# Loading the experts' results behind the node gathers, the record table in two pieces, and bias rows from PSUM

## The edit

Seven things change. The first piece of edges has 56 columns in place of 112. The records come back in two DMAs, columns 0 to 55 and the rest, each with its own semaphore, and the index conversion is split likewise. AG is zeroed by ScalarE, in five parts during the MLP, in place of one memset of VectorE behind it. The two bias rows are copied to PSUM bank 7 and added from there. Pieces 4 and 5 of the second graph's exponentials stand one expert earlier on ScalarE. The loads of the experts' results wait until the 25 node gathers have landed. The carries are loaded from ScalarE's queue in place of SyncE's.

```diff
--- before.py
+++ after.py
@@ -19,9 +19,10 @@
 E1, C1 = 50000, 392
 FULL1, REST1 = E1 // C1, E1 % C1
 CH = 2 * ((P * C1 + T * (2 * P - 1)) // (2 * P))
+BACK = (slice(0, 56), slice(56, CH))
 TURNS = CH // 16
 BATCH, BATCH2 = 14, 16
-STARTS = ((0, 8 * BATCH), (8 * BATCH, C1))
+STARTS = ((0, 4 * BATCH), (4 * BATCH, C1))
 E2, C2 = 32768, 256
 BASE, DIGITS = 15, 3
 HEADS, DH, KR = 8, 32, 4
@@ -323,7 +324,7 @@
 
         (consts, padded, x_in, src_padded, src_in, dst_in, weight_in, recs_filled, edges2_in, recs_zeroed, bd_zeroed, weights_in, signs,
          vec_step, stats_ready, root_ready, cnt_ready, pre_ready, pos1_ready, wxt_ready, wxt_out, wc_ready,
-         wc_out, hh_ready, xr_ready, tp_done, t_out, proj_done, proj_out, sup_ready, mlp_in, recs_back,
+         wc_out, hh_ready, xr_ready, tp_done, t_out, proj_done, proj_out, sup_ready, mlp_in, ag_zeroed,
          kmax_in, kmax_out, exp_go, exp_done, kv_done, kv_out, qc_ready, qt_done, qt_out, at_done, at_out,
          n2_ready, tp2_done, t2_out, hp_done, hid_out, op_done, fx_added, bias_added, op_added, perm_ready, perm_used, place_ready, pick_ready, hist_ready, hist_used,
          sorted2_ready, edge_in, idx2_ready, ends_ready, begins_ready, begin_out, begin_in, chunks_ready, sw_ready, seg_done,
@@ -333,7 +334,7 @@
             sem(n) for n in (
                 "consts padded x_in src_padded src_in dst_in weight_in recs_filled edges2_in recs_zeroed bd_zeroed weights_in signs "
                 "vec_step stats_ready root_ready cnt_ready pre_ready pos1_ready wxt_ready wxt_out wc_ready "
-                "wc_out hh_ready xr_ready tp_done t_out proj_done proj_out sup_ready mlp_in recs_back "
+                "wc_out hh_ready xr_ready tp_done t_out proj_done proj_out sup_ready mlp_in ag_zeroed "
                 "kmax_in kmax_out exp_go exp_done kv_done kv_out qc_ready qt_done qt_out at_done at_out "
                 "n2_ready tp2_done t2_out hp_done hid_out op_done fx_added bias_added op_added perm_ready perm_used place_ready pick_ready hist_ready hist_used "
                 "sorted2_ready edge_in idx2_ready ends_ready begins_ready begin_out begin_in chunks_ready sw_ready seg_done "
@@ -344,6 +345,7 @@
         y_out = [sem(f"y_out{i}") for i in range(4)]
         y_in = [sem(f"y_in{g}") for g in range(KEPT)]
         scattered = [sem(f"scattered{h}") for h in range(2)]
+        recs_back = [sem(f"recs_back{i}") for i in range(2)]
         slot = [sem(f"slot{i}") for i in range(16)]
         rows2_in = [sem(f"rows2_in{h}") for h in range(2)]
         N_CONSTS = 11
@@ -424,7 +426,8 @@
 
             for h in range(2):
                 sp.wait_ge(scattered[h], 16 * C1 // 2)
-            sp.dma_start(REC[:, 0:CH, :], recs.rearrange("(p c) f -> p c f", p=P)).then_inc(recs_back, 16)
+            for some, landed in zip(BACK, recs_back):
+                sp.dma_start(REC[:, some, :], recs.rearrange("(p c) f -> p c f", p=P)[:, some, :]).then_inc(landed, 16)
 
             sp.wait_ge(sorted2_ready, 1)
             sp.dma_start(dedge[1:P, 0:1], DSTS[0:P - 1, C2 - 1:C2]).then_inc(edge_in, 16)
@@ -458,12 +461,12 @@
             for s in range(4):
                 sp.wait_ge(y_out[s], 16 + 16 * 2 * KEPT)
             sp.wait_ge(eo_out, 2 + 8 * GROUPS + NE)
+            sp.wait_ge(nodes_in, 16 * T)
             for g in (2, 3, 4):
                 load_y(sp, g)
             sp.wait_ge(sums_out, 16 * len(PIECES))
             load_y(sp, 0)
-            sp.wait_ge(corr_out, 16)
-            sp.dma_start(carried, corr[0:NP, :].rearrange("(t p) f -> p t f", p=P)).then_inc(corr_in, 16)
+            sp.wait_ge(corr_ready, 1)
             load_y(sp, 1)
 
             for i, g in enumerate(ORDER):
@@ -537,6 +540,8 @@
             for j in range(CH):
                 if j >= 16:
                     gp.wait_ge(seg_done, j - 15)
+                if j == BACK[1].start:
+                    gp.wait_ge(chunks_ready, 2)
                 gp.indirect_dma_start(ROWS[j % 16], None, table1, at_index(POSI, j)).then_inc(slot[j % 16], 16)
 
 
@@ -645,9 +650,14 @@
                                    bias=fb1[:, m:m + 1], scale=1.0).then_inc(hid_out, 1)
                 ahead()
             groups_ahead(act, turned2, gelu)
-
-            act.wait_ge(recs_back, 16)
-            act.activation(POSI[:, :], REC[:, 0:CH, 0], ACT.Copy).then_inc(chunks_ready, 1)
+            for n in range(PARTS_N):
+                act.wait_ge(fx_added, PART * n + PART)
+                act.activation(AG[:, PART * n:PART * n + PART, :].rearrange("p t d -> p (t d)").rearrange("p (a b) -> p a b", b=P),
+                               ones[:, :].unsqueeze(1).to_broadcast([P, PART * KT, P]), ACT.Copy, scale=0.0).then_inc(ag_zeroed, 1)
+
+            for part, some in enumerate(BACK):
+                act.wait_ge(recs_back[part], 16)
+                act.activation(POSI[:, some], REC[:, some, 0], ACT.Copy).then_inc(chunks_ready, 1)
 
             def weigh(j):
                 act.wait_ge(pick_ready, j // BUNCH + 1)
@@ -729,10 +739,12 @@
             for g in range(1, GROUPS - 1):
                 moe(g, 4)
                 piece(g - 1)
-            moe(GROUPS - 1, 4, {1: 4, 2: 5, 3: 6})
+            moe(GROUPS - 1, 4, {0: 4, 1: 5, 3: 6})
             moe(GROUPS, 1)
             act.wait_ge(carry_go, 4)
             act.activation(weight, weight, ACT.Exp, scale=-1.0).then_inc(esc_done, 1)
+            act.wait_ge(corr_out, 16)
+            act.dma_start(carried, corr[0:NP, :].rearrange("(t p) f -> p t f", p=P)).then_inc(corr_in, 16)
             for merge in range(2):
                 act.wait_ge(node_go, merge + 1)
                 act.activation(nexp, nexp, ACT.Exp).then_inc(node_done, 1)
@@ -1227,7 +1239,9 @@
             v(red(K0q, q4, AX.X, ALU.add))
             v(ve.reciprocal(K0[:, 0:T * HEADS], K0[:, 0:T * HEADS]))
             tt(q4, q4, K0q.unsqueeze(3).to_broadcast([P, T, HEADS, KR]), ALU.mult).then_inc(exp_go, 1)
-            v(tt(XN[:, :, :], XN[:, :, :], rowv[:, 0, :].unsqueeze(1).to_broadcast([P, T, D]), ALU.add))
+            bias_row = B[7][:, 192:192 + D]
+            v(cp(bias_row, rowv[:, 0, :]))
+            v(tt(XN[:, :, :], XN[:, :, :], bias_row.unsqueeze(1).to_broadcast([P, T, D]), ALU.add))
 
             ve.wait_ge(kv_done, 1)
             v(ve.reciprocal(small[0:QN, 128:129], B[0][0:QN, 0:1]))
@@ -1360,7 +1374,7 @@
                 for j in range(tiles):
                     t = 4 * g + j
                     ve.wait_ge(fx_added, t + 1)
-                    tt(X[:, t, :], X[:, t, :], rowv[:, 1, :], ALU.add).then_inc(bias_added, 1)
+                    tt(X[:, t, :], X[:, t, :], bias_row, ALU.add).then_inc(bias_added, 1)
                 for j in range(tiles):
                     t = 4 * g + j
                     if tiles == 4:
@@ -1371,10 +1385,11 @@
 
             at_once(digits(0))
             at_once(ranks(0))
+            v(cp(bias_row, rowv[:, 1, :]))
             groups_ahead(ve, center2, mlp_added)
             ve.wait_ge(op_added, 2 + T)
             moved(0)
-            v(ve.memset(AG, 0.0))
+            ve.wait_ge(ag_zeroed, PARTS_N)
 
 
             def pick(b):
@@ -1454,10 +1469,12 @@
 
             v(cp(numbers, iota[:, 0:P].unsqueeze(2).to_broadcast([P, P, BUNCH])))
             v(cp(B[4][:, :], cut(RR, 6912, 512)))
-            ve.wait_ge(recs_back, 16)
-            v(cp(lo16, REC[:, 0:CH, 1]))
+            ve.wait_ge(recs_back[0], 16)
+            v(cp(lo16[:, BACK[0]], REC[:, BACK[0], 1]))
             pick(0)
             pick(1)
+            ve.wait_ge(recs_back[1], 16)
+            v(cp(lo16[:, BACK[1]], REC[:, BACK[1], 1]))
             for j in range(CH):
                 if j % BUNCH == 4 and j + 12 < CH:
                     pick((j + 12) // BUNCH)
```

## The computation

```python
# N = 3125 nodes, D = 256; 50000 edges (src, dst, weight); 32768 edges for the second graph
xn = layernorm(x)
# 1. graph sum over 50000 edges, then a batch norm and tanh
agg = segment_sum(edge_weight[:, None] * (xn @ hamilton(w))[dst], src, N)
gnn = tanh(batchnorm(agg))
# 2. attention over slices and an MLP (both with a bias row: bo, then b2)
fx  = attn(layernorm(xn)) + bo + xn
mix = gelu(layernorm(fx) @ W1 + b1) @ W2 + b2 + fx
x = x + gnn + mix
# 3. graph attention gives 4 gates for each node; two of four experts are mixed
h = layernorm(x) @ W_gat
alpha = softmax of leaky_relu(a_src[src] + a_dst[dst]) over the edges of each dst
gates = softmax of the top 2 of layernorm(segment_sum(h[src] * alpha, dst) + b_gat)
x = x + sum_e gates[e] * (gelu(layernorm(x) @ W1[e] + b1[e]) @ W2[e] + b2[e])
```

## Baseline

| | before |
|---|---|
| median of 3 runs | 1702.32 us |
| the profiled execution, its own time | 1709.15 us |
| its span | 1707.4 us |
| mean granted TensorE clock | 0.87 |
| PE busy | 1277.6 us (75%) |
| DVE busy | 1130.8 us (66%) |
| ACT busy | 507.6 us (30%) |
| POOL busy | 1134.4 us (66%) |
| L530, 392 scatters: busy, first to last start | 399.0 us, 48.1 to 569.3 us |
| L540, 440 gathers: busy, first to last start | 425.1 us, 577.0 to 1135.0 us |
| L563, 25 gathers of nodes: first to last start | 1584.6 to 1617.8 us |

### One profiled run, no edit

How to read it: one execution, slowest core, us unless ns; L and a number is a source line. 1 busy time by engine, 2 the same in 40 slices (tenths; PEclk the granted TensorE clock), 3 DMA queues, 4 the chain that set the end, 5 groups by cost and what they waited for, 6 DMA issues and landing times.

```text
span 1707.4 us, 19212 instructions
## 1 busy us (share of the span) xinstructions
PE 1277.6 (75%) x4677; PEld 786.5 (46%) x4677; DVE 1130.8 (66%) x3533; ACT 507.6 (30%) x986; POOL 1134.4 (66%) x1166
## 2 busy tenths in 40 slices
PE   0007892899999388777777788893899999999428
PEld 0006641455556144444444444562756666666413
DVE  7985548888897689999789999767501102223268
ACT  0004420211122244444344434323332333333210
POOL 2677777777777677777777777740577777775500
PEclk9999965899999579999779999756599999999655
DMA  5001300000000233333333333372012121221632
GB/s 156 8 2 33 105 2 2 2 3 2 2 2 3 69 102 104 104 106 103 104 105 103 103 104 106 105 85 82 9 35 60 47 73 35 61 61 35 178 95 68
DMA packets 97746, 109.33 MB, mean 64 GB/s; under 512 B 41558, under 2 KB 81012, under 8 KB 97652
## 3 DMA queue, kind: packets, MB, share of 16 engines
q0 software_dynamic: 43520, 62.08, 15.9%
q1 hardware_dynamic: 44204, 41.79, 7.7%
q10 hardware_dynamic: 9928, 4.38, 1.0%
HBM read 85.14 MB, written 23.03 MB: 63 GB/s over the span
## 4 chain that ended last, share of the span: by engine, by line
PE 54%; DVE 22%; DMA 8%; issue 5%; ACT 4%; POOL 4%; DVEq 2%; SPq 1%; ACTq 0%; POOLq 0%
PE bank L975 10%; PE bank L964 9%; PE bank L910 9%; DMA RT<-table,POSI 7%; PE bank L882 5%; PE bank L872 5%; PE bank L891 4%; POOL RT L540 2%; ACT RT L654 2%; DVE X L1750 2%; DVE RR L1339 2%; PE bank L850 2%; PE bank L814 2%; DVE RR L1338 1%; PE bank L812 1%
## 5 line engine op out<-in xcount | busy, mean ns | idle before, releaser
L540 POOL DMA_INDIRECT RT<-table,POSI x440 | 425.1, 966 | 140.6 <-PE bank L910 72.9
L530 POOL DMA_INDIRECT recs<-RS,POSI x392 | 399.0, 1018 | 160.4 <-issue 123.2
L910 PE MATMUL bank<-RT 128*128 128x256 f32 x880 | 333.2, 470 | 113.7 <-ACT RT L654 60.3
L654 ACT ACTIVATE RT<-RR,RS 128x128 f32<-128x128 f16 x440 | 230.0, 525 | 330.9 <-PE bank L910 326.5
L554 POOL DMA_INDIRECT RR<-table,SRCSI x256 | 249.1, 973 | 81.7 <-issue 81.7
L910 PEld LDWEIGHTS bank<-RT 128*128 128x128 f32 x880 | 164.8, 220 | 243.5 <-ACT RT L654 149.9
L1338 DVE TENSOR_SCALAR RR<-iota,K,VAL 128x256 f16<-128x256 f16 x516 | 185.4, 359 | 9.6 <-PE bank L872 8.5
L1339 DVE TENSOR_SCALAR RR<-iota,K,KI 128x256 f16<-128x256 f16 x516 | 190.9, 370 | 0.0
L964 PE MATMUL bank<-XN,RQ 128*128 128x512 f32 (+1 forms) x448 | 183.0, 564 | 9.6 <-ACT RT L694 9.2
L975 PE MATMUL bank<-RQ,RT 128*128 128x256 f32 x800 | 176.1, 379 | 0.0
L975 PEld LDWEIGHTS bank<-RQ,RT 128*128 128x128 f32 x800 | 151.8, 190 | 28.2 <-issue 8.6
(11 more groups left out here) (386 smaller groups left out, 1698.6 us busy)
## 6 DMA issues: line engine op xcount, KB each, us to landing
RT<-table,POSI POOLq DMA_INDIRECT x440, 2.7
recs<-RS,POSI POOLq DMA_INDIRECT x392, 2.1
y_dram<-ring_n SPq DMA_DIRECT2D x20, 256.0 KB, 2.2
y_dram<-ring_t SPq DMA_DIRECT2D x20, 256.0 KB, 2.2
RQ<-in_L_ffn_W SPq DMA_DIRECT2D x2, 2048.0 KB, 11.7
RR<-table,SRCSI POOLq DMA_INDIRECT x256, 2.4
RQ<-y_dram SPq DMA_DIRECT2D x8, 512.0 KB, 7.7
RR<-y_dram SPq DMA_DIRECT2D x8, 512.0 KB, 11.7
```

The lines of the kernel that those rows point to most:

```text
L530: gp.indirect_dma_start(recs, at_index(POSI, c), REC[:, c, :], None).then_inc(scattered[h], 16)
L540: gp.indirect_dma_start(ROWS[j % 16], None, table1, at_index(POSI, j)).then_inc(slot[j % 16], 16)
L654: act.activation(SW[j % 8], of_chunk[j // BUNCH % 2][:, :, j % BUNCH], ACT.Copy, scale=REC[:, j:j + 1, 2]).then_inc(sw_ready, 1)
L910: mm(B[j // 2 % 4][:, 0:D], SW[j % 8], ROWS[j % 16], start=(j % 2 == 0), stop=(j % 2 == 1)).then_inc(seg_done, 1)
```

## Forecast, written ahead of the run

The prediction took two stages to gain, each bound by a queue of DMAs: 1702.3 - 12 (front) - 12.5 (end) = 1678 us, 8 times in 10 within 1670 to 1689.

## On the chip

The edit saved 1.3% of the run time.

The changed kernel takes 1680.28 us (median of 4 runs, 1677.81 to 1684.39) against 1702.48 us before (4 runs, 1702.2 to 1703.7): ratio 0.9871, 95% interval 0.9855 to 0.9886. In a later job it took 1681.34 us.

A forecast was written before the change was run, and what follows sets the result against it.

The forecast's parts named there:

- The end: VectorE's 24.00 us idle for the carries behind 16 loads shrinks; second merge begins near 1621 instead of 1633.5, gaining 12.5 us.
- The bias rows: At the scatter of 6.43 us beside VectorE's 6.8 us bias addition: if the PSUM operand frees GpSimd, 5.5 us more.
- The smaller first piece: Before the first scatter: halving the 5.99 us scan and saving on two L1111 passes and sums gains about 6 us.
- From the last scatter to the first gather: In this 7.7 us stretch, a DMA of an eighth of the bytes and a shorter conversion save about 2 us.
- The 12 us for all of the front: From the scatters to the chunks: 13.5 us, counted as 12 since the MLP ends near 557 and ScalarE zeroes.
- The gathers carry a lead on: The 440 gathers follow one another at GpSimd's issue pace and carry the front's gain on.
- Moving pieces 4 and 5 of the exponentials: Second graph's exponentials on ScalarE: moving these pieces is worth at most 1 us either way.
- The way to slower: ScalarE waits for piece 5 too soon, TensorE stands still some 15 us, late loads hold the mix: 1708 us; slower 0.02.

## Afterwards

### Why the prediction was right, and where it was off

The forecast was 1678 us, faster by 24.5; the kernel took 1680.28, faster by 22.2. Two causes carry it. The main one is the end of the kernel, where VectorE's wait for the carries fell from 24.00 to 6.95 us: with the experts' loads not held back and the carries in SyncE's queue again, the changed kernel took 1693.35 us, 13.1 more. The second is that VectorE's bias additions no longer hold up GpSimd's scatters: with the bias rows read from SBUF again it took 1689.12, 8.8 more.

**The end, forecast 12.5 us: right.** The prediction said that the carries would land well before the last node gather, that this gather would land about 3 us after its issue, and that the second merge would begin there. The carries landed at 1595.6 us, before the last node gather was issued at 1600.46; it landed 4.2 us after its issue, at 1604.7; the merge started 28.7 us earlier than before, of which 17.3 had been brought along from further up. That leaves 11.4 us, and 12.6 between the changed kernel's trace and the one with the two changes put back. The experts' loads, now started at 1604.8 us, stay ahead of the mix: no wait of VectorE in the mix is for a load, and from the second merge to the end it took 73.9 us in the kernel before, the changed kernel and every variant of it.

What the forecast did not see is that its two changes only work together. With the loads no longer held back but the carries on ScalarE's queue, the kernel took 1697.77 us, worse than with both put back: the carries' load in a queue of its own took 21.8 us beside the big loads, against 11.5 behind them in their queue and 4.4 when they wait. With the loads held back but the carries in SyncE's queue, the kernel took 1712.94 us, since they stand behind 16 loads that now start late, and VectorE waited 43.71 us. The trace of the first of these shows why the second queue lost: from 1603 to 1613 us the DMA engines served 1961 packets of 96 bytes from the carries' queue and 1964 of 1 KB from the other, so the carries' rows went out no faster than big packets did, while the node gathers took 28% of the engines' time as well. That a second queue gets its turns beside the first agrees with the Trainium skill, "DMA: Bandwidth & Descriptors", section "Queues, rings and completion order": each DMA engine goes round the queues it has work for, a packet at a time.

**The bias rows, forecast 5.5 us: right in kind, too small.** The prediction counted only the one scatter of 6.43 us beside the 6.8 us addition, and that one cost what it said: with the rows read from SBUF again the scatters fell 5.5 us behind the changed kernel's there. It left out the additions of the second bias row in the MLP, where before four scatters took 2.7 to 3.65 us, the one of 3.65 held by four additions of X and XN and four of X and the row without a gap between them. With the row in PSUM the scatter beside that block took 1.04 us in the changed kernel and 2.32 in three of its variants; it is then held by the additions of X and XN at most, which still read SBUF twice. Together the bias rows moved the last scatter by 10.3 us. VectorE's own addition took 6.82 us in either form, after one copy of 0.42 us. This agrees with the Trainium skill, "SBUF — State Buffer", section "Who interferes with whom": a VectorE instruction with two inputs in SBUF contends with a GpSimd instruction that reads SBUF, and one with at most one such input does not, unless it runs in a mode that takes both ports. The scatters read records and indices from SBUF.

**The smaller first piece, forecast 6 us: this step failed.** The first scatter started 4.9 us earlier, as the scan became 2.9 us shorter but began 1.1 us later, and VectorE's work from the scan's end to that scatter became 3.1 us shorter. The prediction took that lead as carried to the end, since GpSimd issues its scatters without gaps. Hold-ups ate it: VectorE's passes over the second piece became wider, and scatters beside them took 2.58, 1.98, 3.05 and 1.99 us. It is the same hold as beside the bias additions: each of the four ended 0.83 or 0.84 us after one of these passes, which read two tensors from SBUF. By the 29th scatter 2.1 us of the lead were left against the changed kernel with a first piece of 112 columns, and only 0.8 against the kernel before. That variant took 1682.36 us, 2.1 more, which its runs do not tell from no difference. The first piece doesn't only set a start; it moves VectorE's work under the scatters.

**From the last scatter to the first gather, forecast 2 us: right.** The traces show 7.7 us before and 4.7 after, so 3.0: from the issue of the record table's load to its conversion 2.3 us less, and in the conversion 0.7. The zeroing, which moved to ScalarE, has no part in it: before, VectorE had finished it at 564.3 us and still waited for the records; now it ran from 553.36 to 559.25 us, before the first part of the table arrived at about 559.7.

**The 12 us for all of the front were too low.** The parts made 13.5, and the prediction held 1.5 back because the MLP ends near 557 us. VectorE added the last MLP tile at 557.28 us, so the MLP's end was close but never last. In the traces the first gather moved by 16.8 us: the scatters had gained 1.0 by the 101st, 6.6 past the first bias addition and 13.8 at the last, and 3.0 came behind them. That is more than the timed parts below give; the profiled execution of the kernel before was 6.7 us over its timed median, and where it lost them is not known.

**The gathers carry a lead on: right between these two kernels, not to the microsecond.** From the first gather of the chunks to the last node gather the lead changed from 16.8 to 17.3 us. With the bias rows read from SBUF, though, the lag of 10.4 us at the first gather was 8.4 at the first gather of the second graph's edges. Moving pieces 4 and 5 of the exponentials can hold at most 0.3 us: the lead was 16.8 us at the first gather of the second graph's edges (1239.07 to 1222.30 us) and 17.1 at the first node gather. The way to slower that the prediction named, TensorE standing still some 15 us because ScalarE waits for such a piece, did not happen: from 1240 to 1600 us its longest wait for ScalarE was 3.1 us, against 3.8 before.

The parts as timed, 13.1, 8.8 and 2.1 us, and 3.0 from the traces, make 27.0 against a measured 22.2 (23.4 in the last job). They compare times of different jobs, and the kernel before varies by 7 us from run to run (1701.0 to 1707.9). By the ratios to the kernel before, the end is worth 9.2 us, the bias rows 7.0, and the first piece nothing. In the traces the parts at the second merge are 12.6, 8.5, 2.6 and 3.0, together 26.7 of 28.7. So the shares are good to a few microseconds; the end and the bias rows stand clear of that, in this order. The forecast came out close partly by luck: the lead of the first piece, counted 3 to 6 us too high, and the bias rows, counted 1.5 to 5 too low, nearly cancelled.

### What to carry to other kernels

Before a small load is given a queue of its own to escape big ones, look at what is in flight beside it: here it took twice as long there, being served packet for packet with them, and only holding the big loads back (the mix needed them only later) made the move pay. When GpSimd issues indirect DMAs back to back, its longest issues in the trace name the VectorE instructions beside them; an operand moved to PSUM freed it, for one copy of 0.42 us on VectorE. And a head start won by splitting work counts only as far as the first place where the other part's work, now larger, stands in its way.

### What the runs showed of the hardware

A GpSimd scatter whose issue takes 0.96 us took 6.43 us beside one VectorE addition of 6.8 us with both inputs in SBUF, and 0.95 with one of them in PSUM. In all eight traces 64 scatters took over 1.5 us, and 62 of them ended 0.82 to 0.84 us after the end of a TENSOR_TENSOR or SCALAR_TENSOR_TENSOR with two tensors read from SBUF; the additions with one of them in PSUM never held one.

A DMA of 300 KB in 96-byte rows took 4.3 to 4.9 us with the big loads held back, 9.4 to 11.5 as the 17th in one queue with them, and 21.8 in a second queue beside them, where 1961 of its packets went out beside 1964 of the big loads' in the same 10 us. The scatter of the carries landed after 2.2 us with no big loads about and 5.8 to 6.1 beside them; the last node gather landed after 3.3 to 4.2 us even with no big load in flight, and after 9.1 to 10.3 beside them.
